# The last layer's weight setup moved from the head of its block into the last attention unit

## The edit

The scaled weights, their upper part and their lower part move from the drain slot into the slot of unit 31. The bias rows and columns and the query transposes move from the back block into the drain slot of the heads block, between the transposes of unit 31, and write three of the score banks. VectorE's additions and ScalarE's copy of the query weights follow them there. Semaphores and buffers move with them.

```diff
@@ LastWeights
+    def rows(self, pe):
+        pe.wait_ge(self.beta_done, KT)
+        for kt in range(KT):
+            last = pe.matmul(self.banks[0], self.beta_bc[:, kt, :], self.w_in[:, kt, D:3 * D],
+                             start=(kt == 0), stop=(kt == KT - 1))
+        last.then_inc(self.rows_done, 1)
+        for e in range(KT):
+            for kt in range(KT):
+                last = pe.matmul(self.banks[1][:, e:e + 1], self.w_in[:, kt, e * P:(e + 1) * P],
+                                 self.gb[:, KT + kt:KT + kt + 1], start=(kt == 0), stop=(kt == KT - 1))
+        last.then_inc(self.bq_done, 1)
+    def query_transposes(self, pe):
+        pe.wait_ge(self.wg_done, KT)
+        for e in range(KT):
+            for kt in range(KT):
+                last = pe.transpose(self.banks[2][:, e * D + kt * P:e * D + (kt + 1) * P],
+                                    self.w_g[:, kt, e * P:(e + 1) * P], self.ident[:, :])
+        last.then_inc(self.wqt_tr, 1)
+    def bias_rows(self, dve):
+        dve.wait_ge(self.small_in, self.SMALL)
+        dve.wait_ge(self.rows_done, 1)
+        dve.tensor_tensor(self.b_kv[:, :], self.b_kv[:, :], self.banks[0], ALU.add).then_inc(self.bkv2_done, 1)
+        dve.wait_ge(self.bq_done, 1)
+        dve.tensor_tensor(self.bq2[:, :], self.banks[1][:, 0:KT], self.b_q[:, :], ALU.add).then_inc(self.bq2_done, 1)
+    def query_weights(self, act):
+        act.wait_ge(self.wqt_tr, 1)
+        act.activation(self.wq_t, self.banks[2].rearrange("p (e d) -> p e d", e=KT),
+                       ACT.Copy).then_inc(self.wqt_done, 1)
@@ heads_block
+        def ends(u):
+            return isinstance(u.h, int) and u.h == H - 1 and u.o == 1
@@ scalar, slot
+                if ends(u):
+                    act.wait_ge(qklo_done, 4 * 2 * H)
+                    act.wait_ge(wlo_done, H)
+                    last_w.scaled(act)
                 if drains(u):
                     norm2.roots(act, 0)
                     norm2.roots(act, 1)
-                    act.wait_ge(qklo_done, 4 * 2 * H)
-                    act.wait_ge(wlo_done, H)
-                    last_w.scaled(act)
                 sign(0, 5); weights_t(0, 1); exp(0, 4); total(0, 3); z_upper(-1, 1); qk_upper(1, 2)
-                if drains(u):
+                if ends(u):
                     act.wait_ge(scores_done, 8 * (2 * H - 1))
                     last_w.upper(act)
+                if drains(u):
+                    last_w.query_weights(act)
@@ gpsimd, slot
+                if ends(u):
+                    last_w.lower(pool)
                 if drains(u):
-                    last_w.lower(pool)
                     pool.wait_ge(norm2.norm, 2)
@@ vector, slot
                     norm2.moments(dve, 0)
                     norm2.moments(dve, 1)
+                    last_w.bias_rows(dve)
                     dve.wait_ge(scores_done, 8 * (2 * H - 1))
@@ tensor, slot
-                transposes(-1, 8); transposes(-1, 9); project(1, Q0); transposes(-1, 10); transposes(-1, 11)
+                transposes(-1, 8); transposes(-1, 9); project(1, Q0)
+                if drains(u):
+                    pe.wait_ge(max_done, 8 * 2 * H)
+                    last_w.rows(pe)
+                transposes(-1, 10); transposes(-1, 11)
+                if drains(u):
+                    last_w.query_transposes(pe)
@@
                 if drains(u):
-                    pe.wait_ge(max_done, 8 * 2 * H)
+                    pe.wait_ge(last_w.bkv2_done, 1)
+                    pe.wait_ge(last_w.bq2_done, 1)
                     norm2.transposes(pe, 0, norm_banks)
@@
                 if drains(u):
+                    pe.wait_ge(last_w.wqt_done, 1)
                     norm2.transposes(pe, 1, norm_banks)
@@ back_block
             norm2.statistics(dve, 2)
-            bias_rows()
             norm2.statistics(dve, 3)
@@
-                if g == 0:
-                    pe.wait_ge(bkv2_done, 1)
-                    pe.wait_ge(wqt_done, 1)
@@
-            setup()
             keys_values(0)
```

More of the change, by code:

```diff
@@ L222 @@
     wil_done: object
-    SMALL = 16 * 5
+    wq_t: object
+    b_kv: object
+    b_q: object
+    bq2: object
+    ident: object
+    rows_done: object
+    bq_done: object
+    wqt_tr: object
+    bkv2_done: object
+    bq2_done: object
+    wqt_done: object
+    banks: list
+    SMALL = 16 * 5
+    def rows(self, pe):
[26 more added lines that the diff above has]
+                       ACT.Copy).then_inc(self.wqt_done, 1)
     def scaled(self, act):
@@ L874, in heads_block @@
         norm_banks = [s[:, a:a + CH] for s in scores for a in (0, CH)]
+        last_w.banks.extend(norm_banks)
+        def ends(u):
+            return isinstance(u.h, int) and u.h == H - 1 and u.o == 1
         def drains(u):
@@ L1498, in back_block @@
         h32 = rot_flat[:, 0:3 * CH].rearrange("p (i n) -> p i n", i=3)
-        wq_t = rot_flat[:, 3 * CH:4 * CH].rearrange("p (k n) -> p k n", k=KT)
+        wq_t, bq2, bkv2_done, bq2_done = last_w.wq_t, last_w.bq2, last_w.bkv2_done, last_w.bq2_done
         m_sum, m_dif = (head_raw[:, a:a + P] for a in (2 * KT * P, 2 * KT * P + P))
@@ L1504, in back_block @@
         norm2.xn.append(sb("b_xn1", [P, T // B, D]))
-        bq2 = sb("b_bq2", [P, KT])
         xa = sb("b_xa", [P, TB, R])
@@ L1536, in back_block @@
         tables_in = sem("b_tables_in")
[L1537 to L1541, removed]
         bqbc_done = sem("b_bqbc_done")
-        wqt_done = sem("b_wqt_done")
         mats_done = sem("b_mats_done")
@@ L1602, in query_weights @@
             def query_weights():
-                act.wait_ge(wqt_tr, 1)
-                act.activation(wq_t[:, :, :], bank[5][:, :].rearrange("p (e d) -> p e d", e=KT),
-                               ACT.Copy).then_inc(wqt_done, 1)
                 act.wait_ge(bq2_done, 1)
@@ L1718, in _ @@
         def _(dve):
[L1719 to L1724, removed]
             def key_value(t):
@@ L1919, in _ @@
         def _(pe):
[L1920 to L1936, removed]
             def keys_values(g):
@@ L2127, in build @@
                 *[ctx.enter_context(nc.semaphore("l_" + name)) for name in (
-                    "ones_done", "wg_done", "beta_done", "wih_done", "wil_done")])
+                    "ones_done", "wg_done", "beta_done", "wih_done", "wil_done")],
+                rot[:, :, :, :].rearrange("p a b n -> p (a b n)")[:, 3 * CH:4 * CH].rearrange("p (k n) -> p k n", k=KT),
+                b_kv_sb, b_q_sb, ahead_sb("l_bq2", [P, KT]), ident,
+                *[ctx.enter_context(nc.semaphore("l_" + name)) for name in (
+                    "rows_done", "bq_done", "wqt_tr", "bkv2_done", "bq2_done", "wqt_done")], [])
             def load_last_layer(sp):
```

## What the kernel has to compute

```python
xn = _layernorm(x)
x = x + L0_attn(xn) + L0_ffn(xn)
xn = _layernorm(x)
x = x + L1_attn(xn) + L1_ffn(xn)

def L1_attn(X):                                  # in the second layer
    Xn = _layernorm(X) * gamma + beta
    Q, K, V = split(Xn @ W_in + b_in, 3)
    K, V = rotary(K), rotary(V)
    A = 0.5 * sum(cos_sim(K) * cos_sim(V), -2) + 0.5
    return (A[:, None, :] * Q) @ W_out + b_out + X
```

## The kernel as it stood

| what | value |
|---|---|
| three executions | 1230.92 us median (1227.86 to 1235.57) |
| the profiled execution, its span | 1232.51 us, 1230.8 us |
| busy share: PE, DVE, ACT, POOL | 95%, 79%, 78%, 76% |
| 1070 to 1094 us (slot of unit 31): PE, ACT, POOL busy; PE clock | 19.83, 21.03, 13.48 us; 1.00 |
| 1094 to 1103 us (drain, value product): PE, ACT busy; PE clock | 7.55, 6.00 us; 0.81 |
| 1103 to 1112 us (drain, end): PE, POOL busy; PE clock | 5.18, 7.03 us; 1.00 |
| 1112 to 1119 us (back block starts): PE, DVE busy; PE clock | 4.98, 5.65 us; 0.60 |
| 1119 to 1128 us: PE, DVE busy; PE clock | 8.24, 8.16 us; 0.74 |
| 1128 to 1145 us: PE, DVE busy; PE clock | 16.73, 15.67 us; 1.00 |

### One profiled run, no edit

One profiled execution on the slowest core, in us unless ns is written; L12 is line 12 of the kernel. 1 busy time (PEld: TensorE's weight loads), 2 busy tenths in 40 slices (PEclk: granted clock), 3 DMA queues, 4 the chain that ended last, 5 costly groups with the idle time before them and its releaser, 6 DMA issues. The chain is left out here.

```text
span 1230.8 us, 21042 instructions
## 1 busy us (share of the span) xinstructions
PE 1173.3 (95%) x6434; PEld 980.0 (80%) x6434; DVE 972.3 (79%) x2082; ACT 959.5 (78%) x2036; POOL 931.3 (76%) x941
## 2 busy tenths in 40 slices
PE   6999899869999999999999999999999999888998
PEld 4778788647888888888888888888888888766888
DVE  6777312267999999999999899999999999769765
ACT  3788522248999999999999999999999999974432
POOL 1544422379999999999999999999999999845321
PEclk9999999878999999999999999999999999998879
DMA  6454300103011010110101101011010100001001
GB/s 211 167 180 154 104 1 1 30 1 99 10 44 36 18 49 6 52 35 18 35 19 53 30 23 35 19 52 31 22 36 18 53 18 23 18 1 60 1 18 52
DMA packets 56205, 56.36 MB, mean 46 GB/s; under 512 B 2976, under 2 KB 44320, under 8 KB 56096
## 3 DMA queue, kind: packets, MB, share of 16 engines
q1 hardware_dynamic: 55280, 54.42, 13.9%
q10 hardware_dynamic: 816, 0.60, 0.2%
HBM read 36.14 MB, written 18.87 MB: 45 GB/s over the span
## 5 line engine op out<-in xcount | busy, mean ns | idle before, releaser
L1168 POOL TENSOR_TENSOR a_g<-a_g,a_e 128x128 f32<-128x128 f32 (+7 forms) x256 | 361.7, 1428 | 5.4 <-ACT a_e L1027 2.7
L1235 DVE CUSTOM_DVE_ANT_0 a_e<-a_scores,a_g 128x128 f32<-128x128 f32 (+7 forms) x256 | 189.9, 756 | 27.2 <-issue 13.5
L1264 DVE SCALAR_TENSOR_TENSOR l_rot<-a_bank,a_bias,a_sin 64x512 f32<-64x512 f32 x256 | 192.0, 750 | 3.7
L1027 ACT ACTIVATE a_e<-a_e,a_nmax 128x128 f32<-128x128 f32 (+7 forms) x256 | 192.2, 778 | 0.0
L1036 ACT ACTIVATE a_e<-a_g 128x128 f32<-128x128 f32 (+7 forms) x256 | 176.2, 688 | 13.6 <-POOL a_g L1168 13.1
L1403 PE MATMUL a_bank<-ident,a_g 128*128 128x128 f32 x1152 | 169.9, 275 | 9.2 <-POOL a_g L1168 4.0
L1018 ACT ACTIVATE a_g<-a_scores 128x128 f32<-128x128 f32 (+7 forms) x256 | 162.7, 651 | 17.7 <-PE a_scores L80 13.5
L1183 POOL TENSOR_TENSOR l_rot<-l_rot 128x512 f32<-128x512 f32 x128 | 165.2, 1290 | 11.8 <-DVE l_rot L1264 11.7
L1403 PEld LDWEIGHTS a_bank<-ident,a_g 128*128 128x128 f32 x1152 | 136.2, 141 | 23.5 <-POOL a_g L1168 8.4
L1318 DVE SCALAR_TENSOR_TENSOR acc<-a_bank,a_rec,acc 128x256 f32<-128x256 f32 x256 | 107.0, 478 | 28.0 <-PE a_bank L1446 28.0
L78 PE MATMUL a_bank<-xt_hi,a_w_hi 128*128 128x512 f32 x256 | 108.5, 424 | 7.8 <-DVE l_rot L1264 4.2
(11 more groups left out here) (246 smaller groups left out, 3362.7 us busy)
## 6 DMA issues: line engine op xcount, KB each, us to landing
v_scr<-f_v_out SPq DMA_DIRECT2D x64, 256.0 KB, 2.4
a_v<-v_scr SPq DMA_DIRECT2D x32, 512.0 KB, 4.6
a_raw<-in_w_qkv SPq DMA_DIRECT2D x16, 385.5 KB, 3.3
acc<-in_x SPq DMA_DIRECT2D x4, 512.0 KB, 7.1
a_raw_o<-in_w_o SPq DMA_DIRECT2D x16, 128.0 KB, 2.1
out<-acc SPq DMA_DIRECT2D x8, 256.0 KB, 2.1
f_raw_v<-in_w_qkv SPq DMA_DIRECT2D x3, 518.0 KB, 5.5
f_idx<-in_idx SPq DMA_DIRECT2D x2, 688.0 KB, 10.3
```

Source lines behind the costliest of these rows:

```text
L1027: act.activation(r, r, ACT.Exp, bias=nmax[:, w.batch, t:t + 1], scale=1.0).then_inc(exp_done, 1)
L1168: pool.tensor_tensor(a, a, e[:, t % 4, 0:(t + 1) * P], ALU.mult).then_inc(mult_done, 1)
L1235: dve.tensor_tensor_reduce(e[:, j % 4, 0:(j + 1) * P], scores[j % 2][:, score_columns(j)], g[:, j % 4, 0:(j + 1) * P], SCALE, 0.0, ALU.mul ...
L1264: last = dve.scalar_tensor_tensor(out=rot_b[b:b + 64, m % 2, :], in0=ps[a:a + 64, :], scalar=bias[a:a + 64, mat:mat + 1], in1=sin[a:a + 64 ...
```

## Expected

It took the back block's opening setup chain, then VectorE's first eviction and second normalisation, to hold the key and value products. Sum: 1230.9 - 2.6 + 0.2, about 1228.5 us, range 1223.5 to 1232.5.

## Measured

Run time stayed within half a per cent, down by 0.31%.

| what | before | after |
|---|---|---|
| median of 20 executions each | 1233.6 us | 1229.47 us (1226.13 to 1233.99) |
| ratio | | 0.9969, 95% interval 0.9959 to 0.998 |
| the profiled execution's span | 1230.8 us | 1224.4 us |

The ratio stands for 3.8 us less (2.5 to 5.1). The kernel before came out at 1233.6 us over 20 executions, above its first three.

What follows compares the result with a forecast made beforehand.

Steps and rivals of the forecast that it cites:

- the main mechanism: Back block's opening: removing the setup chain lets key and value products start at about 1112.2, 7.5 us earlier.
- That 7.6 us can't be kept whole: Back block: the fourth product waits for VectorE's first eviction, the next group for its second normalisation, limiting the 7.5 us gain.
- The term of 2.6 us for the back block: Back block: VectorE loses additions and a wait, about 1.6 us, plus 0.8 us at first eviction; later program moves about 2.6.
- TensorE dense behind the second normalisation: Back block: TensorE is dense behind VectorE's second normalisation, so the later program moves by about 2.6 us.
- The block boundary within 0.3 us: Start of the back block: added work and savings ahead of it leave the boundary within 0.3 us.
- ScalarE's extra work: Last unit: 2.4 us of scaled weights and 1.05 us of rounding, of which about 1.8 us reach the last transposes.
- GpSimd's earlier lowering: Ahead of the back block: GpSimd's 2.39 us lowering leaves the end of the block, worth about 0.2 us.
- the step of the rows: Ahead of the last transposes: TensorE's rows fit in the wait there, 1.55 us before and longer after the change.
- A busier TensorE keeps the clock: Value product: a busier TensorE should keep the clock, 0.81 before; matmuls at 0.23 instead of 0.43 us, up to 1.4 us.

Runs made afterwards that it cites:

- the change with load: Two unused 128x512 GpSimd products added beside VectorE's first normalisation of the back block, against the changed kernel; ratio to the kernel before 1.0001 (0.9986 to 1.0015).
- filler alone: Unused matmuls and transposes put around the last unit's transposes, nothing moved, against the kernel before; ratio 0.9993 (0.9983 to 1.0004).

## Review

### Why the prediction was right, and what was mis-sized

The forecast was a gain of 2.4 us from 1230.9, 1228.5 us with a range of 1223.5 to 1232.5. The time was 1229.47 us, in the range, and the kernel before gave 1233.6 over 20 executions: the gain was 3.8 us (ratio 0.9969, 0.9959 to 0.998). The direction was right, and so was the main mechanism; the term of the back block was sized at about half of what it was, and a step ahead of the block was wrong. That the time came within 1 us of the forecast is in part luck: the start of the sum, 1230.9 us from three executions, was 2.7 us low, and the gain 1.4 us too small.

**Main cause, as forecast.** Before, the back block opened with bias rows, bias columns and query transposes on TensorE, additions on VectorE and a copy on ScalarE, and the key and value products started 7.60 us into the block. With this setup moved into the drain slot they start at once, and their second group starts 11.27 us into the block in place of 16.93. With only the scaled weights moved and the setup left in place the kernel took 1.0006 (0.999 to 1.0022) of the time before, against 0.9969 with both. So the gain comes with the move of the setup, 4.6 us between the two kernels. What ScalarE and GpSimd lost in the drain slot gave at most 1.2 us, by the interval, and more likely cost a little. A part of the 4.6 us can lie in the drain slot, where the setup fills waits of TensorE: matmuls and transposes of unused result in their place, with nothing moved, took 0.9993 of the time before (0.9983 to 1.0004), between 2.1 us less and 0.5 more.

**That 7.6 us can't be kept whole: right.** VectorE holds the products back: the fourth waited 1.02 us for the first eviction, and the transposes ahead of the second group 0.67 us for the second normalisation.

**The term of 2.6 us for the back block: mis-sized.** The step took VectorE's normalisations at their old lengths of 3.07 and 3.78 us and let only the additions, their wait and the wait for the first product fall away, 2.4 us. But two more things depended on when VectorE got there. GpSimd's products wait for tables from memory, and began 7.2 us into the block before and 7.5 after; VectorE, early now, did the first normalisation ahead of them in 1.38 us and the second partly so in 3.08, together 2.39 us less. And TensorE did 8 of its 16 transposes while it waited, so that the second group followed the end of the second normalisation 0.5 us sooner. The second group thus came 5.66 us earlier into the block, not 2.6.

That GpSimd slows the normalisations is shown from both sides, and what it costs isn't a plain sum. With GpSimd's products held back in the kernel before, both normalisations took 1.38 us and the time stayed (0.9997, 0.9986 to 1.0009), because TensorE, late by the setup, set the second group at 16.91 us all the same. With 2.16 us of GpSimd work added to the changed kernel, they took 3.86 and 5.31 us, the second group came at 16.94 us and the gain was gone (1.0001, 0.9986 to 1.0015). Of the 5.67 us by which the group came later, 4.7 are VectorE's and 1.0 is TensorE's lower clock behind its wait. The change itself took 2.39 us off the normalisations, half of what this load put on, and no run has the change with them at their old lengths, so the part of the 3.8 us that this explains is not measured. The setup's removal shifted the bound of the block's head from TensorE to VectorE, and what it pays depends on how far GpSimd leaves VectorE alone.

The Trainium skill, SBUF — State Buffer, section "SBUF: two separate sides", describes the port pair that VectorE and GpSimd share as an exclusive lock, held for a whole instruction. By that rule, the trace agrees: four normalising instructions took 1.38 us alone and 5.31 beside three of GpSimd's products, of 1.04 to 1.27 us each, and an addition of 2.41 us.

**Not foreseen: part is given back.** A 128x2 instruction of VectorE for the ternary thresholds took 1.91 us, 0.17 before, and ended at 1127.64, with GpSimd's residual additions at 1127.62. TensorE waited 1.17 us for the eviction behind it, a wait that it didn't have before. In the kernel with GpSimd's products held back the same instruction took 2.25 us. The forecast had TensorE dense behind the second normalisation. Of the 5.66 us the profiles have 4.8 left at the column sums of the gate, and 82.4 and 82.5 us remained to the end, so nothing else took or gave later. Over all executions the gain was 3.8 us (2.5 to 5.1), and two profiles can't say more closely where it lies: the profile with the waits of the drain slot filled and nothing moved was 3.4 us shorter than that of before from unit 31 to the column sums (73.41 against 76.80), and the executions together only 0.9.

**The block boundary within 0.3 us: the sum right, one step wrong.** Counted from ScalarE's fourth sign of unit 31, ahead of everything that changed, the block began after 40.57 us before and 40.64 after. ScalarE's extra work was put at 1.8 us: alone it cost 1.40. The bias rows and columns were to fit in the wait ahead of the last transposes, at no cost. They didn't: GpSimd's product that the transposes wait for ended 0.05 us ahead of them before and 0.86 after, and the value product began 0.36 us later on top of the 1.40. The clock over the value product was put at up to 1.4 us: from its start to the output products it took 1.56 us less. GpSimd's earlier lowering was put at 0.2 us: the stretch from the output products to the block's first TensorE instruction shrank by 0.13 (9.28 to 9.15). ScalarE's term was 0.4 us too large and the step of the rows 0.36 us too small, and that these cancel is luck.

**A busier TensorE keeps the clock: not settled.** In the three profiles with the waits filled (the change, the change with load, filler alone) the granted clock was 1.00 from the sign of unit 31 to the boundary. In the three with them open it fell once each: to 0.77 and 0.53 over the value product, and, in the kernel that differs from before only in the back block, to 0.79 in the slot of unit 31. That third fall lies ahead of every wait that the change fills, and behind the open waits the value product ran at full clock. So over the value product it is two falls of three against none of three. All executions together don't decide it: the granted clock over the whole program was 0.972 on average in 35 executions of the kernel before, 0.972 in 12 with filler alone, and 0.974 in 20 of the change. The clock differs at the head of the back block too, where the first 8 us had 0.58 before and 0.79 after, and the 9 behind them 0.81 and 1.00.

### What to carry to other kernels

When a chain at a block's head is taken away, redo the schedule of the engine that bounds next, with its instructions at the lengths they have at their new times: an instruction slowed by a neighbour may get clear of it, or a short one may run into it. A slow instruction costs something only where its engine bounds: 4.1 us of interference taken away changed nothing in one kernel, and 4.7 us added took the whole gain from the other. Setup work can go into waits of the stage before at little cost (here the boundary moved by 0.07 us), but set its length against the wait: the matmuls ahead of the last transposes held these back by 0.8 us. And where the clock falls in one execution and not in the next, one profile doesn't price the change.

### What the runs showed of the hardware

- VectorE's tensor_scalar beside GpSimd: four of 128x256 took 1.38 us alone, and 3.07 to 5.31 beside products and additions of GpSimd. One of 128x2 took 1.91 and 2.25 us in place of 0.17. The evictions from PSUM (0.74 us) and the statistics (1.40 us for four) kept their times beside it.
- TensorE's clock fell over the value product behind waits of 1.55 and 1.45 us around the unit's last transposes (to 0.77 and 0.53 in two kernels), and in a third execution it stayed at 1.00 there behind waits of 1.55 and 1.35 us, and had fallen to 0.79 some 20 us earlier, in a stretch with a wait of 1.85 us. The block boundary came at the same distance either way, 40.52 us after the sign in the third execution and 40.57 in the kernel before. Behind a wait of 3.48 us for an eviction the products came at the lower clock, 0.43 us apart in place of 0.23.
